# Moving two gather quarters of a staged one-hot table from the fifth chunk to the last chunk of each propagation step

## The diff under test

In every one of the first eight steps VectorE makes only the scatter half of the stage behind the fifth chunk. Its two gather quarters are made behind the last chunk, ahead of that chunk's own stage, so five pieces stand there instead of three. In every stage the scatter half now comes ahead of the gather quarters. ScalarE, TensorE and SyncE run the same program.

```diff
--- before.py
+++ after.py
@@ -414,6 +414,9 @@
         SPREAD = 2
         STAGES = [(it, c) for it in range(K0 - 1) for c in range(NCH) if c != NCH - 2 and (it < K0 - 2 or c < 2)]
         assert len(STAGES) == 2 * T
+        AT_CHUNK = [n for it in range(K0 - 1) for n in ((3, 3, 3, 3, 1, 0, 5) if it < K0 - 2 else (3, 3, 0, 0, 0, 0, 0))]
+        assert sum(AT_CHUNK) == 6 * T
+        PIECES = {(n // NCH, n % NCH): (sum(AT_CHUNK[:n]), sum(AT_CHUNK[:n + 1])) for n in range(len(AT_CHUNK))}
 
         def bank_of(m, q):
             return m + 4 if m < SPREAD and q % 2 else m
@@ -1518,12 +1521,18 @@
                     vec.wait_ge(S[f"ohs_out{half}"], t * 16 + 16)
                     vec.tensor_tensor(ohs_half[half], nodes(n), pairs(sls_h[:, t * C + c:t * C + c + n], n), ALU.is_equal
                                       ).then_inc(S["ohs_made"], 1)
-                def gather_one_hots(k):
-                    for q in (2 * k, 2 * k + 1):
-                        r = q % len(turn_slots)
-                        vec.wait_ge(S[f"turn_moved{r}"], 32 * (q // len(turn_slots)) + 16)
-                        vec.tensor_scalar(turn_slots[r].bitcast(F8), turn_slots[r].bitcast(I8), -1.0, lane[:, :], ALU.add, ALU.is_equal,
-                                          saturate=False).then_inc(S["turn_made"], 1)
+                def gather_one_hots(q):
+                    r = q % len(turn_slots)
+                    vec.wait_ge(S[f"turn_moved{r}"], 32 * (q // len(turn_slots)) + 16)
+                    vec.tensor_scalar(turn_slots[r].bitcast(F8), turn_slots[r].bitcast(I8), -1.0, lane[:, :], ALU.add, ALU.is_equal,
+                                      saturate=False).then_inc(S["turn_made"], 1)
+
+                def piece(j):
+                    k, part = j // 3, j % 3
+                    if part == 0:
+                        scatter_one_hots(k // 2, k % 2)
+                    else:
+                        gather_one_hots(2 * k + part - 1)
                 for half in range(2):
                     vec.sem_inc(S[f"ohs_out{half}"], 16)
 
@@ -1537,10 +1546,8 @@
                         low_sums(i, n + 1)
                         if not turn:
                             new_nodes(i, n)
-                        if (it, c) in STAGES:
-                            k = STAGES.index((it, c))
-                            gather_one_hots(k)
-                            scatter_one_hots(k // 2, k % 2)
+                        for j in range(*PIECES[it, c]):
+                            piece(j)
                         if c in at:
                             stages(*at[c])
                 def wide(tab, a, b):
```

## The computation

```python
def _L0_gnn_ref(feat, edge_src, edge_dst):        # K = 10, ALPHA = 0.1
    deg = segment_sum(ones, edge_dst, n)
    norm = power(clip(deg, 1.0, None), -0.5)[:, None]
    feat_0 = feat
    h = feat
    for _ in range(K):
        msg = h[edge_src] * norm[edge_src]
        agg = segment_sum(msg, edge_dst, num_segments=n)
        h = (1.0 - ALPHA) * (agg * norm) + ALPHA * feat_0
    return h
...
h = maximum(_layernorm(x), 0.0)
x = x + _L0_gnn_ref(h, src, dst)
# then attention over the edges (L1), a weighted mean (L2) and a gated sum (L3)
```

## Baseline

| what | value |
|---|---|
| time, median of 3 runs | 1078.92 us (1078.78 to 1084.02) |
| profiled execution, its own time | 1075.39 us |
| its span in the profile | 1073.4 us |
| VectorE busy | 917.2 us (85%) |
| TensorE matmul busy | 888.8 us (83%) |
| ScalarE busy | 726.9 us (68%) |
| propagation matmuls, line 2032 | 1750, 347.8 us busy |
| stage, gather quarters, line 1525 (two tiles) | 100, 58.0 + 14.9 us busy |
| stage, scatter halves, line 1519 | 50, 51.6 us busy |

### Profiler output for the unedited kernel

How to read it: one execution, slowest core, us unless ns; L and a number is a source line. 1 busy time by engine, 2 the same in 40 slices (tenths; PEclk the granted TensorE clock), 3 DMA queues, 4 the chain that set the end, 5 groups by cost and what they waited for, 6 DMA issues and landing times.

```text
span 1073.4 us, 31152 instructions
## 1 busy us (share of the span) xinstructions
PE 888.8 (83%) x11997; PEld 674.4 (63%) x11997; DVE 917.2 (85%) x1296; ACT 726.9 (68%) x1535; POOL 657.2 (61%) x548
## 2 busy tenths in 40 slices
PE   4898878787999999999999967777778348984997
PEld 2666668674544555555455557777777348984996
DVE  7959989998777977888777669999999789997997
ACT  3342249995765676666661259999899348994997
POOL 1038888888877787878788778888860011221342
PEclk9988986877999999999999979999999669997999
DMA  8663426663677777787774084766753398755774
GB/s 166 125 161 75 93 54 229 228 224 105 179 216 215 211 224 225 212 225 205 224 205 98 2 242 160 227 209 209 226 165 135 116 418 299 261 172 176 250 262 132
DMA packets 146646, 202.79 MB, mean 189 GB/s; under 512 B 45632, under 2 KB 113696, under 8 KB 146538
## 3 DMA queue, kind: packets, MB, share of 16 engines
q1 hardware_dynamic: 130329, 186.09, 53.5%
q10 hardware_dynamic: 2465, 13.60, 5.5%
q0 software_dynamic: 13744, 1.59, 3.4%
HBM read 134.06 MB, written 66.59 MB: 187 GB/s over the span
## 4 chain that ended last, share of the span: by engine, by line
PE 39%; DVE 30%; DMA 11%; issue 8%; ACT 8%; SPq 2%; DVEq 1%; ACTq 0%; POOL 0%; POOLq 0%
PE ps L2032 16%; PE ps L1889 4%; PE ps L1812 3%; DVE arena L1210 3%; PE ps L1788 3%; PE ps L1838 3%; ACT arena L776 3%; PE ps L1876 3%; DMA h_room<-lane_rows 2%; PE ps L1821 2%; DVE arena L1215 2%; DMA hl_room<-ohs_table 2%; DVE hl_room L1441 2%; DVE hl_room L1444 2%; DVE base_room L1444 2%
## 5 line engine op out<-in xcount | busy, mean ns | idle before, releaser
L712 POOL DMA_INDIRECT w_table<-wpa,slot_i x425 | 599.7, 1411 | 192.6 <-issue 192.6
L2032 PE MATMUL ps<-arena,hl_room 125*128 125x500 f16 (+1 forms) x1750 | 347.8, 355 | 4.4 <-DVE hl_room L1482 2.7
L2032 PEld LDWEIGHTS ps<-arena,hl_room 125*128 125x128 f16 x1750 | 166.2, 98 | 157.8 <-issue 7.7
L1788 PE MATMUL ps<-arena 125*128 125x128 f16 x1300 | 117.6, 220 | 42.3 <-ACT arena L776 40.9
L732 POOL TENSOR_TENSOR xs_room<-xs_room,arena x100 | 47.8, 478 | 156.0 <-ACT arena L811 146.6
L776 ACT ACTIVATE arena<-ps 128x384 f32<-128x384 f32 x325 | 129.4, 512 | 4.2 <-PE ps L1792 3.9
L1792 PE MATMUL ps<-arena 125*128 125x64 f16 x1300 | 114.9, 193 | 0.0
L1788 PEld LDWEIGHTS ps<-arena 125*128 125x128 fp8e4 x1300 | 83.3, 97 | 44.7 <-issue 41.8
L893 ACT ACTIVATE part_room<-ps 128x500 f16<-128x500 f32 (+1 forms) x70 | 37.8, 539 | 107.7 <-PE ps L2032 107.6
L1812 PE MATMUL ps<-arena 125*128 125x64 f16 x2600 | 89.5, 196 | 20.6 <-DVE arena L1661 11.0
L1495 DVE SCALAR_TENSOR_TENSOR part_room<-ps,part_room 128x500 f16<-128x500 f32 (+1 forms) x70 | 43.4, 621 | 68.9 <-ACT part_room L893 68.5
(11 more groups left out here) (316 smaller groups left out, 1699.6 us busy)
## 6 DMA issues: line engine op xcount, KB each, us to landing
hl_room<-ohs_table SPq DMA_DIRECT2D x25, 832.0 KB
arena<-oht_table SPq DMA_DIRECT2D x50, 416.0 KB, 4.1
h_room<-lane_rows SPq DMA_DIRECT2D x148, 104.0 KB
hl_room<-in_edge_attr_dram ACTq DMA_DIRECT2D x17, 750.0 KB
ohs_table<-xs_room SPq DMA_DIRECT2D x25, 448.0 KB, 4.2
arena<-ohd_table SPq DMA_DIRECT2D x13, 832.0 KB, 18.2
arena<-kvt_table SPq DMA_DIRECT2D x25, 416.0 KB, 6.3
arena<-oht_table SPq DMA_DIRECT2D x5, 2000.0 KB, 9.1
```

Of the source, the lines that this page charges most:

```text
L712: pool.indirect_dma_start(w_table, bass.IndirectOffsetOnAxis(slot_i[:, u:u + 1], 0), wpa[:, u], None).then_inc(S[f"w_out{g % 2}"], 16)
L1788: pe.matmul(ps[:, m % RING, o:o + 2 * D], kv_words[0:P, at, k * (L // 2):(k + 1) * (L // 2)].bitcast(F8), parts[:, k if k < T else t, i, D ...
L2032: last = pe.matmul(ps[:, c, 0:w], hl[0:P, u, s, :], adj[:, s, at:at + w], start=(s == 0), stop=(s == T - 1))
```

## Measured

Slower: a run takes 0.62% more time than it did.

The changed kernel takes 1088.36 us (median of 9 runs, 1084.47 to 1091.79), the kernel before on the same chip 1082.60 us (9 runs). The ratio is 1.0062, 95% interval 1.0041 to 1.0082: slower by about 6.7 us by the ratio (the medians are 5.8 us apart).

A forecast was written before the change was run, and what follows sets the result against it. The prediction took the kernel to be bound by TensorE during the stages; -8 us of regained waits plus 9.6 us of new ones gave about +2 us, so 1081 us, with a range of 1071 to 1092 us.

The forecast's parts named there:

- the side named likelier than faster: Whole kernel: slower by over 0.5%, chance 0.37, against 0.25 for faster by over 0.5% and 0.38 for within 0.5%.
- the 8 us to be won back: TensorE's waits for VectorE late in a step, 8.4 us in all, nearly all regained by moving the gathers: -8 us.
- 9.6 us of new waits: At the second gather behind the fourth chunk, waiting for its quarter: 1.2 us a step left, 8 x 1.2 = 9.6 us.
- some 4.5 us later in every step: SyncE's store of the moved quarters and everything behind it, next stage's loads and stores too, delayed by this much.
- nearly all of the 8.4 us can come back: Behind the fifth chunk: moving both gathers and their wait for a DRAM quarter away regains nearly all TensorE loses to VectorE.
- 1.1 us hidden: At the fourth chunk's second gather: making the scatter half first hides 1.1 us of its wait.
- 2 us of slack: Slack ahead of TensorE absorbs some 2 us of the fourth chunk's second-gather wait in each step.
- had room, as was said: Behind the last chunk VectorE has time for 1.3 us more work, its work staying the same in sum.
- The strongest way to the other side: Ring of slots catches up: held transfers find idle queues, land in 3.5 us; old waits vanish, none come: 1071 us.

## Looking back

### Why the forecast of the time held, and which of its steps did not

The forecast was 1081 us, 2 us slower than before, with 1071 to 1092 us as its range; the changed kernel measured 1088.36 us. The time fell inside the range and on the side named likelier than faster, but it was slower by over three times the forecast's 2 us (6.7 us by the ratio; the kernel before, 1078.92 us when the forecast was made, has 1082.60 us over nine runs), since one of the two terms of the sum was absent: the 8 us to be won back. The other, 9.6 us of new waits, is near the 9.7 us that lie between TensorE's waits with the gathers moved and no hold (7.8 us) and those of the changed kernel (17.5 us). That it came so near is luck in part, as it was counted on an engine that did not wait.

**The main cause.** VectorE reaches the two moved gathers only behind the last chunk, and SyncE, which issues all loads and stores in one order, stands before their stores until then: this is the hold. With the gathers left where they were, and only the signal to SyncE held back until the last chunk, the kernel took 1092.71 us against 1075.49 us before (ratio 1.0163). With VectorE's new program kept and the signal put back behind the fifth chunk (the two quarters are loaded from another row and stored unmade, and the moved gathers work on a spare tile), it took 1073.51 us (ratio 0.9990), where the change itself has 1.0062. The change's loss of about 7 us is the hold. In its own trace SyncE's waits for VectorE's gathers rose from 12.7 to 27.9 us. The forecast had this mechanism right, and its size nearly: it said that everything behind the stores goes some 4.5 us later in every step, and the trace shows 3.2 us at one step's end (the next stage's first kv store stands 4.7 us behind VectorE's gather after the change, 1.5 us before). On the page "DMA: Bandwidth & Descriptors" of the Trainium skill, section "Anatomy of one DMA — SWDGE (gpsimd) path", a wait for a semaphore is said to happen on the issuing sequencer ahead of the dispatch, and the DMA engines not to wait. The trace agrees as to the issuing side: SyncE's held store leaves at 452.22 us, 2.9 us behind the end of the issue ahead of it, and the next stage's four loads leave only behind it.

**The step that failed: nearly all of the 8.4 us can come back.** The forecast read TensorE's 8.4 us of waits from the place of the fifth chunk's gathers: a gather waits for its quarter, the scatter half follows, then the sums. It took -8 us for moving them. With the gathers gone from this place and no hold, TensorE still waited 7.8 us and the time was that of before. The wait that the chain of waits showed on VectorE was only where the late transfers were felt, as SyncE's round of stores and loads has no slack to speak of. This is shown by one more load of 88 KB in each of the 50 stages of the kernel before, some 21 us of issuing, which made it 19.7 us longer (1095.98 against 1076.30 us); whether by its issue or by its bytes is open. Take VectorE's gathers away, and ScalarE waits in their place: 58.7 us for rows against 20.0.

The forecast also added the two terms as if each stood alone, and they don't. From the kernel before, taking the gathers away brought nothing clear of noise (ratio 0.9990, 0.9967 to 1.0012), and the hold on top of it cost about 8 us (1081.63 against 1073.51 us). In the other order the hold alone cost 17 us, and taking the gathers from the fifth chunk then gave 11 us back (1092.71 to 1081.63 us).

**The step that named the wrong engine.** The new waits were forecast on VectorE, at the second gather behind the fourth chunk, 1.2 us a step and 9.6 us in all. VectorE's waits for rows fell from 4.4 to 0.6 us. ScalarE's rose from 20.0 to 89.8 us, and its copies of the chunk's sums stand behind its own stage, which is how they reach TensorE: 17.5 us of waits in place of 8.4. The moved quarters hold the kv loads too, and the forecast had looked at the turn loads alone. In all ten of TensorE's waits of 0.9 us or more for new nodes ScalarE's rows were late by 1.5 to 3.1 us just before, and VectorE's in one, by 0.24 us. With the gathers moved but kept ahead of the scatter halves, VectorE did wait 9.3 us for rows, near the 9.6 us forecast, and the kernel was as slow as with 0.6 us of such waits (ratios 1.0059 and 1.0062): they cost nothing that is seen. The sum of ScalarE's waits is no measure of the loss either, as the kernel with no hold has 58.7 us of them and the time of before. The run meant to part the two engines (kv quarters ahead of the late turn stores, 1095.11 us) held the transfers in another place and doesn't tell. The size had a slip of its own: the forecast's 4.5 us of delay less 1.1 us hidden and 2 us of slack leave 1.4 us a step before anything is made up, not 1.2, and its own rows have the store at 443.33 and the first gather made at 448.2 us, 4.9 us apart.

**The rest.** Scatter half first was counted as hiding 1.1 us of the delay. By itself it changed nothing that is seen (1074.11 us, ratio 0.9989, 0.9960 to 1.0018), and the move with the old order measured the same as the change (ratio 1.0059 against 1.0062). The pieces behind the last chunk had room, as was said. The strongest way to the other side, that held transfers land faster and catch up, did not come: a step that began with 3.2 us of delay still had ScalarE waiting 2.6 us for rows behind the fifth chunk, where it waited 0.8 us before.

### What to carry to other kernels

An instruction moved to a free place on its engine also moves its signal. Before it is moved, ask which queue waits for that signal in order, and what stands behind it there: here two gathers of about 0.7 us each held back the loads of ScalarE and of VectorE itself. And a wait that the chain shows on one engine is not that engine's to give back while a shared round of transfers has no slack; the cheapest question is to put one transfer more into the round and see whether its whole cost arrives.

### What the runs showed of the hardware that was not expected

The two effects don't add. With the signal held, taking the gathers away from the fifth chunk made the kernel faster by about 11 us (1092.71 against 1081.63 us); with the signal in its old place it made no difference (ratio 0.9990). Where the gathers stay, eight of TensorE's nine longer waits stand behind them; where they are moved, all ten stand behind ScalarE's stage. All transfers of a stage go through SyncE here, and its round is full: most of SyncE's single issues take 0.33 to 0.49 us in the timelines, nine stand in a stage, and in the chain of waits before a 104 KB store took 3.83 us until the load that wanted its slot could follow. One more load of 88 KB per stage, an issue of 0.43 us, was worth 19.7 us over 50 stages.
